# One full-precision product for the attention's out projection instead of three split ones

**Profile.** The page is one execution under the profiler, slowest core; times in us unless marked ns, Lnnn a source line. Parts: engine busy times, 40 slices in busy tenths (PEclk is TensorE's granted clock), DMA queues, the critical chain, the costliest instruction groups (busy, mean ns, idle before and its releaser), DMA issues.

```text
span 1907.4 us, 40047 instructions
## 1 busy us (share of the span) xinstructions
PE 1881.5 (99%) x11380; PEld 1416.6 (74%) x11380; DVE 1447.6 (76%) x5787; ACT 1066.6 (56%) x3356; POOL 326.8 (17%) x483
## 2 busy tenths in 40 slices
PE   7999999999999999999998999999999999999999
PEld 5788888888888888888886666666666666666665
DVE  5888887878787887878786777777777777777774
ACT  4887877778787877778774333333233333332332
POOL 4422222222222222222220000000000000000000
PEclk9999999999999999999998999999999999999999
DMA  8100000000000000000000000000000000000000
GB/s 215 28 7 3 6 4 5 6 3 6 3 6 3 6 4 5 6 3 6 0 2 1 3 4 7 6 6 6 6 6 1 6 6 6 6 6 6 6 1 12
DMA packets 26059, 20.00 MB, mean 10 GB/s; under 512 B 6753, under 2 KB 23297, under 8 KB 25985
## 3 DMA queue, kind: packets, MB, share of 16 engines
q1 hardware_dynamic: 25984, 19.20, 3.8%
HBM read 14.97 MB, written 4.23 MB: 10 GB/s over the span
## 4 chain that ended last, share of the span: by engine, by line
PE 97%; DVE 2%; DMA 1%; issue 0%; ACT 0%; POOL 0%; SPq 0%; ACTq 0%; DVEq 0%; POOLq 0%
PE bank L328 25%; PE bank L329 20%; PE bank L330 19%; PE bank L517 15%; PE bank L980 11%; PE bank L511 4%; PE bank L930 1%; PE bank L999 1%; PE bank L357 0%; PE bank L524 0%; PE bank L344 0%; DMA mod_rows<-s_sb 0%; DVE s_sb L1208 0%; DVE qk_lo L1185 0%; DMA s_sb<-n_L_ffn_gate_weight_dram 0%
## 5 line engine op out<-in xcount | busy, mean ns | idle before, releaser
L1085 ACT ACTIVATE s_sb<-s_sb,smin 128x256 f32<-128x256 f32 (+1 forms) x1024 | 457.5, 448 | 181.8 <-DVE smin L1208 181.5
L565 ACT ACTIVATE act_sb<-bank 128x512 f32<-128x512 f32 x336 | 200.6, 597 | 545.4 <-PE bank L330 545.3
L1208 DVE CUSTOM_DVE_ANT_0 s_sb<-bank,causal 128x256 f32<-128x256 f32 (+1 forms) x1024 | 322.8, 353 | 153.0 <-issue 132.3
L328 PE MATMUL bank<-hT_hi,wgu_hi 128*128 128x512 f32 x672 | 379.1, 564 | 0.6 <-DVE x_all L1215 0.6
L597 DVE TENSOR_TENSOR prod_sb<-bank,act_sb 128x512 f32<-128x512 f32 x336 | 231.4, 689 | 167.4 <-PE bank L330 120.5
L517 PE MATMUL bank<-hid,wd 128*128 128x512 f32 x672 | 342.8, 591 | 0.0
L821 POOL TENSOR_TENSOR vn<-v_sb,rz 128x256 f32<-128x256 f32 x256 | 157.3, 615 | 697.4 <-DVE rz L1197 697.4
L330 PE MATMUL bank<-hT_hi,wgu_lo 128*128 128x512 f32 x672 | 266.9, 397 | 0.0
L329 PE MATMUL bank<-hT_lo,wgu_hi 128*128 128x512 f32 x672 | 264.5, 394 | 0.0
L607 DVE TENSOR_TENSOR hid<-bank,prod_sb 128x512 f32<-128x512 f32 x320 | 220.2, 688 | 45.0 <-PE bank L517 36.3
L328 PE MATMUL bank<-qk_hi 64*128 64x256 f32 (+1 forms) x1024 | 243.9, 301 | 0.8 <-DVE qk_lo L1185 0.6
(11 more groups left out here) (170 smaller groups left out, 3486.7 us busy)
## 6 DMA issues: line engine op xcount, KB each, us to landing
mod_bc<-mod_rows SPq DMA_DIRECT2D x32, 128.0 KB, 2.9
out_dram<-x_all SPq DMA_DIRECT2D x16, 256.0 KB, 2.3
stage<-in_L_attn_W_qkv_dram SPq DMA_DIRECT2D x1, 1536.0 KB, 7.9
stage<-in_L_attn_W_o_dram SPq DMA_DIRECT2D x1, 512.0 KB, 8.9
s_sb<-in_L_wmod_dram SPq DMA_DIRECT2D x1, 384.0 KB, 2.9
x_all<-in_L_attn_x_dram SPq DMA_DIRECT2D x1, 256.0 KB, 3.6
stage<-L_ffn_anchor_w_gate_dram SPq DMA_DIRECT2D x1, 256.0 KB, 7.8
stage<-n_L_ffn_anchor_w_up_dram SPq DMA_DIRECT2D x1, 256.0 KB, 7.9
```

The source lines that it names most:

```text
L328: pe.matmul(dst, lhs_hi, rhs_hi, start=start, stop=False)
L565: act.activation(act_sb[:, q], pG[q][:], ACT.Silu).then_inc(silu_done, 1)
L1085: ins = act.activation(s_sb[:, n, cols], s_sb[:, n, cols], ACT.Exp, bias=smin[:, n, k:k + 1], scale=-1.0, accum_out=zsum[:, j % 2, k, h:h ...
L1208: ins = dve.tensor_tensor_reduce(s_sb[:, n, cols], pS[h][:, cols], causal[:, cols], 1.0, 3e38, ALU.add, ALU.min, smin[:, n, k:k + 1])
```

**Old kernel.**

| | us |
|---|---|
| median of three runs | 1911.83 |
| profiled execution, its own time | 1909.13 |
| its span in the profile | 1907.4 |
| TensorE matmuls busy | 1881.5 (99%) |
| VectorE busy | 1447.6 (76%) |
| ScalarE busy | 1066.6 (56%) |
| chain that ended last, TensorE's share | 97% |
| `attend` products (L980), 2048 instructions | busy 225.0 |
| VectorE's low part (L1192), mean of one | 0.420 |
| mean granted clock of TensorE | 0.993 of full speed |

**Computes.**

```python
x = L0_attn_x                                  # (32, 256, 128) float32
h = _layernorm(x) * (1 + ca) + sa
normed = h * rsqrt(mean(h * h) + EPS)
qkv = (normed @ W_qkv.T + b_qkv).reshape(..., 16, 64, 3)
scores = where(causal_mask, -inf, einsum('bqhd,bkhd->bhqk', q, k))
attn = softmax(scores, axis=-2)
z = einsum('bhqk,bkhd->bqhd', attn, v).reshape(..., 1024)
x = x + ga * (z @ W_o.T + b_o)                 # out projection: the change is here
...                                            # second norm, routing, experts
```

**Change tried.** The two split copies of the out weights become one float32 copy, evicted by ScalarE alone. The weighted sums are evicted once, by ScalarE, as float32, and the semaphore `z_done` of that eviction stands where `z_lo_done` stood. VectorE's `z_low` is gone, and `project_out` is a single float32 product.

```diff
-        woT_hi = sb("woT_hi", [P, PAIRS, D], F32R)
-        woT_lo = sb("woT_lo", [P, PAIRS, D], F32R)
+        woT = sb("woT", [P, PAIRS, D])
...
-        zT_hi = sb("zT_hi", [P, 2, S], F32R)
-        zT_lo = sb("zT_lo", [P, 2, S], F32R)
+        zT = sb("zT", [P, 2, S])
...
                 dve.wait_ge(w_hi_done, n + 1)
+                if lo is None:
+                    dve.engine_nop().then_inc(pro_ev, 1)
+                    continue
...
             if not (isinstance(g, int) and g == 0):
-                pe.wait_ge(z_lo_done, g)
+                pe.wait_ge(z_done, g)
...
-            pe.wait_ge(z_lo_done, g + 1)
+            pe.wait_ge(z_done, g + 1)
             if j == 0 and not is_first(b):
                 pe.wait_ge(att_done, b)
-            three(pe, pO[:, 0:S], woT_hi[:, j, :], woT_lo[:, j, :], zT_hi[:, j % 2], zT_lo[:, j % 2],
-                  start=(j == 0), stop=(j == PAIRS - 1)).then_inc(o_ps, 1)
+            pe.matmul(pO[:, 0:S], woT[:, j, :], zT[:, j % 2], start=(j == 0), stop=(j == PAIRS - 1)).then_inc(o_ps, 1)
...
-                act.activation(zT_hi[:, j % 2], pZ[:, 0:S], ACT.Copy).then_inc(z_hi_done, 1)
+                act.activation(zT[:, j % 2], pZ[:, 0:S], ACT.Copy).then_inc(z_done, 1)
...
-            def z_low(g, j):
-                dve.wait_ge(z_hi_done, g + 1)
-                dve.tensor_tensor(zT_lo[:, j % 2], pZ[:, 0:S], zT_hi[:, j % 2].bitcast(F32),
-                                  ALU.subtract).then_inc(z_lo_done, 1)
...
                     mask_and_min(g, j, (0,))
-                    if j >= 2 or not is_first(b):
-                        z_low(g - 2, j)
                     mask_and_min(g, j, (1,))
...
-            z_low(NB * PAIRS - 2, PAIRS - 2)
             route(dve, 0, 6)
             route(dve, 0, 7)
-            z_low(NB * PAIRS - 1, PAIRS - 1)
```

More of the change, by code:

```diff
@@ L207, in adaln_block_kernel @@
         z_ps = sem("z_ps")
-        z_hi_done = sem("z_hi_done")
-        z_lo_done = sem("z_lo_done")
+        z_done = sem("z_done")
         o_ps = sem("o_ps")
@@ L647, in attention_weights @@
             else:
-                parts = woT_hi[:, jj:jj + 4, :], woT_lo[:, jj:jj + 4, :]
+                return woT[:, jj:jj + 4, :].rearrange("p j n -> p (j n)"), None, 1.0
             hi, lo = (w.rearrange("p j n -> p (j n)") for w in parts)
```

**After the run.** The kernel now needs 4.6% more time.

| | before | after |
|---|---|---|
| median | 1912.51 us (4 runs, 1909.08 to 1913.23) | 1999.44 us (4 runs, 1998.81 to 2001.99) |
| ratio | | 1.0461 (1.0443 to 1.0479) |
| profiled execution, its own time | 1909.13 us | 2001.99 us |
| span | 1907.4 us | 2000.3 us |
| TensorE busy | 1881.5 us | 1939.6 us |

What follows compares the result with a forecast made beforehand. The prediction took TensorE to bound the kernel in steady attention, by its queue time per pair of heads. 1911.8 us + 18 for the product - 4 for both ends and fewer weight splits = 1926 us, range 1914 to 1936 us.

Steps and rivals of the forecast that it cites:

- The bound: Steady attention: TensorE is never shown waiting, so its queue time for a pair of heads, read from instruction starts, counts.
- The product: Out projection in steady attention: one full-precision product, 0.62 us with boundaries, 0.07 us longer per pair, +18 us over 256.
- the rival by which full-precision products would be cheap: Out projection at 0.29 us per 256 columns, as in attention: saves 0.07 us a pair, 1890 us; chance of faster 0.11.
- the one on the low part: Steady attention loop: removing VectorE's low part, 0.42 us a pair, is worth nothing, as VectorE idles a fifth of the time.
- The gain at both ends: First and last sequences: TensorE waits 5.2 us for the low part; 3 us back, plus 1 us for fewer weight splits.
- The first term: The out projection's full-precision product in steady attention, +18 us over 256 pairs.
- the second too high by 2 us: The 4 us taken off: 3 us of waits at first and last sequences, 1 us of weight splits before the loop.

**Why the prediction was wrong.**

The main cause of the 87 us is the place of VectorE's loop in its instruction stream, and not the arithmetic that was changed. Taking the low part away removed 14 VectorE instructions ahead of the attention loop, so the loop began 9 instructions ahead of a boundary between two 8 KB pieces of code and touched four pieces, not three. From then on it was fetched again in every pass: 116 packets on the instruction queue against 52, VectorE standing for about 3 and 1.4 us at each of 13 back edges, TensorE waiting up to 1.7 and 1.2 us behind it and then working at the lower clock (1.2 GHz; granted 0.52 and 0.80 in two windows of 5 us) for some 7 us. A pass of two sequences took 68.3 us, and 62.6 us without the stops. Sixteen idle instructions at the start of VectorE's stream, with the rest of the change as it is, gave 1930.35 us for 1999.44 us: this is 69 us of the 87.

The Trainium skill, in "Runtime: NRT & Kernel Launch", section "Instruction fetch mechanics", says that most engines hold 32 KiB of instructions (512), and that a taken branch to code outside the present window forces a fetch before execution can go on. The trace agrees with the second: behind a back edge at 224.0 us a packet starts at 224.95 us, and VectorE goes on at 227.13 us. The first agrees with the cases here if one piece is read ahead: three pieces of 8 KB and one more are 32 KB and stayed, four and one more did not. That one is read ahead is an inference, from five packets a pass where the loop touches four pieces, the last three of them at 230.00, 255.47 and 278.87 us without such a stop of VectorE.

The same section has the refill come in blocks of 16 KiB (256 instructions). The packets that the slow kernels added were 8 KB, and blocks of 256 instructions do not fit the runs: VectorE's loop starts 127 instructions later in the old kernel moved by 113 idle instructions (1985.29 us) than in the changed kernel (1999.44 us), so only one of the two could start just ahead of such a block, and the other would have lain within two of them, which is what 32 KiB hold. Both were slow. Here the measurement decides.

Point by point:

- The bound. TensorE was said to bound steady attention, its cost read from the distance of starts. That held with the loop in place: with the 16 idle instructions TensorE carries 98% of the chain. In the changed kernel as it is it did not hold, with 57%.
- The product. It was priced from the experts' down projection at 0.43 us for 256 columns, 0.62 us with both boundaries, +18 us in all. The trace has 0.63 us, and with the product alone the kernel took 21 us more (1932.18 against 1910.92 us). This step was right, and the rival by which full-precision products would be cheap, 1890 us, fell with it.
- The step that failed is the one on the low part: VectorE idles a fifth of the time, "so in the steady loop that is worth nothing". It took removed work on an engine with slack to be free, and counted only busy time; where the loop's instructions lie stood in no term of the sum. With the low part removed alone and the three products kept, the kernel was 70 us slower (1981.12 against 1910.92 us).
- The gain at both ends, 4 us, was too high. Between the kernel with the product alone (1932.18 us) and the changed kernel with 16 idle instructions (1930.35 us) lie 1.8 us. TensorE's wait for the low part at the attention's end, 3.5 us, became a wait for GpSimd's scaled values, also 3.5 us, and GpSimd waits there in its turn for VectorE's reciprocal.

With the loop back in a good place the kernel took 1930 us where the prediction had 1926 us: the product cost 21 us and not 18, the two ends gave 1.8 us and not 4. The first term was nearly right, the second too high by 2 us; what was missing are the 69 us of the loop's place.

**What to carry to other kernels.**

In a kernel with hardware loops an engine's instructions have places as well as durations: adding or removing a few ahead of a loop, even on an engine with slack, can push its body over one more piece of fetched code and cost a stall in every pass. Whether the kernel pays for the stall depends on who waits: in the attention loop it cost 5.6 us a pass, in the experts' loop, where TensorE waits for nothing, the same kind of stop of 2.7 us cost nothing. When a small edit brings waits that come once a pass and a reciprocal, copy or the like stands idle for "issue" right behind a back edge, compare the packets on the instruction queue first, and shift the stream by some idle instructions at a place where the engine waits anyway. Judge such an edit only with the loop brought back to a good place, or two effects are read as one.

**What the runs showed of the hardware that was not expected.**

- Idle instructions can be worth 69 us: 1999.44 us without, 1930.35 us with 16 of them, and the same kernel at 2007.78 us (one run) with 4.
- Two stops of VectorE of 3.1 and 1.4 us, 4.5 us together, cost the kernel 5.6 us a pass, more than the stops, though VectorE is busy only 71% of the time without them: TensorE waits 2.9 us, and the granted clock of 0.52 and 0.80 in the two windows of 5 us behind the first wait costs about as much again.
- The kernel before fetches VectorE's code again in every pass of its experts' loop, five packets and a stop of 2.7 us a pass, and it costs nothing: TensorE is never shown waiting in that stage.
- From the start of the out projection to the next scores, one float32 product of 128x128 weights on 256 columns takes 0.63 us and three float32r products take 0.55 us. The 0.08 us are 21 us over 256 pairs (1932.18 against 1910.92 us).
